# Attention and experts on one core: the sixth exponential tile's sum moved to VectorE, the denominators and one maximum pair moved up on TensorE

## The diff under test

GpSimd's `sums` stops one tile earlier, and VectorE adds the sixth tile (`last_sum`) ahead of `invert`. GpSimd waits for that addition before its next instruction. The denominators' product stands behind the third value tile instead of behind the fifth. The third maximum pair stands directly behind the second, ahead of the third score tile. The last unit, whose `SUM` holds two tiles only, keeps its sum on GpSimd.

```diff
-        def sums(u, par, split=True, tiles=KT):
+        def sums(u, par, split=True, tiles=KT - 1, whole=False):
             s, pr = SUM[par], PR[par]
             if split:
+                if not isinstance(u, int) or u > 0:
+                    pool.wait_ge(sum_done, u)
                 weights_low(u + 2)
             pool.wait_ge(exp_done, u * STU + 2)
-            nc.gpsimd.tensor_tensor(s[:, :, :], pr[:, 0], pr[:, 1], ALU.add).then_inc(sum_step if tiles > 2 else sum_done, 1)
+            nc.gpsimd.tensor_tensor(s[:, :, :], pr[:, 0], pr[:, 1], ALU.add)\
+                .then_inc(sum_done if whole and tiles == 2 else sum_step, 1)
             for t in range(2, tiles):
                 pool.wait_ge(exp_done, u * STU + t + 1)
                 pool.wait_ge(sum_step, u * (KT - 2) + t - 1)
                 nc.gpsimd.tensor_tensor(s[:, :, :], s[:, :, :], pr[:, t], ALU.add)\
-                    .then_inc(sum_step if t < tiles - 1 else sum_done, 1)
+                    .then_inc(sum_done if whole and t == tiles - 1 else sum_step, 1)
...
-        sums(UNITS - 1, 1, split=False, tiles=LAST_SUMS)
+        sums(UNITS - 1, 1, split=False, tiles=LAST_SUMS, whole=True)
...
+        def last_sum(u, par):
+            dve.wait_ge(exp_done, u * STU + STU)
+            dve.wait_ge(sum_step, (u + 1) * (KT - 2))
+            nc.vector.tensor_tensor(SUM[par][:, :, :], SUM[par][:, :, :], PR[par][:, KT - 1], ALU.add).then_inc(sum_done, 1)
...
             if prev:
+                last_sum(u - 1, other)
                 invert(u - 1)
                 norm_out(u - 1)
...
         token_norm(0)
+        last_sum(UNITS - 2, 0)
         invert(UNITS - 2)
         norm_out(UNITS - 2)
...
-        FIRST_J, LAST_J = range(KT - 1), range(KT - 1, KT)
+        FIRST_J, LAST_J = range(KT // 2), range(KT // 2, KT)
...
             max_scores(u + 1, other, 1)
+            next_max(u + 1, other, (2,))
             score_tile(u, par, 2)
-            next_max(u + 1, other, (2, 3))
+            next_max(u + 1, other, (3,))
             score_tile(u, par, 3)
```

## The computation

```python
# x (2, 512, 128), context (2, 154, 128), 16 heads of 64, 16 experts of 64, top 4 of 2 groups of 4
lat = layernorm(layernorm(x)) ; ctx = layernorm(context)          # with gains and offsets
q = (lat @ Wq) * 64 ** -0.5 ;  k, v = concat([ctx, lat]) @ Wk, @ Wv   # 666 keys
alphas = softmax(q k^T - max)                                      # per batch and head
x = x + (alphas @ v) @ Wo
n = layernorm(x)
y = sum_e comb[t, e] * (silu(n w1_e) * (n w3_e)) w2_e              # comb from sigmoid gates
x = x + y + (silu(n ws1) * (n ws3)) ws2
```

## Baseline

| | us |
|---|---|
| median of three runs | 382.39 |
| the profiled execution: its time, its span | 382.06, 380.3 |
| TensorE busy in the span | 352.9 (93%) |
| VectorE, ScalarE, GpSimd busy | 257.5, 177.6, 209.2 |
| one steady unit, from GpSimd's first sum to the next | 18.32 |
| busy in that unit: TensorE, VectorE, ScalarE, GpSimd | 18.19, 12.61, 9.17, 12.58 |
| VectorE's inversion waits for the denominators' product, over 60.0 to 300.0 | 60.5 in 13 times |

### One profiled run, no edit

How to read it: one execution, slowest core, us unless ns; L and a number is a source line. 1 busy time by engine, 2 the same in 40 slices (tenths; PEclk the granted TensorE clock), 3 DMA queues, 4 the chain that set the end, 5 groups by cost and what they waited for, 6 DMA issues and landing times.

```text
span 380.3 us, 5938 instructions
## 1 busy us (share of the span) xinstructions
PE 352.9 (93%) x2113; PEld 212.3 (56%) x2113; DVE 257.5 (68%) x440; ACT 177.6 (47%) x223; POOL 209.2 (55%) x124
## 2 busy tenths in 40 slices
PE   0679999999999999999999999999999987999976
PEld 0357474747474756565665656574747453366542
DVE  5897885858484948576676758585858662368564
ACT  2258382827272736354554546363626473047330
POOL 3357979858494949494949494858566511000000
PEclk9999999999999999999999999999999989899999
DMA  6600000000000000000000000000000002500060
GB/s 146 207 25 16 7 16 14 23 22 9 21 7 20 14 16 14 16 14 14 16 14 14 15 14 16 16 11 14 0 14 2 7 2 78 155 0 2 31 218 31
DMA packets 13690, 12.22 MB, mean 32 GB/s; under 512 B 2260, under 2 KB 10952, under 8 KB 13672
## 3 DMA queue, kind: packets, MB, share of 16 engines
q1 hardware_dynamic: 13384, 11.92, 10.5%
q10 hardware_dynamic: 288, 0.07, 0.1%
HBM read 11.39 MB, written 0.59 MB: 31 GB/s over the span
## 4 chain that ended last, share of the span: by engine, by line
PE 85%; ACT 6%; DVE 5%; issue 1%; DMA 1%; POOL 1%; DVEq 0%
PE psS L972 21%; PE psX L982 21%; PE psX L946 6%; PE psS L939 5%; ACT PR L418 5%; PE psS L916 4%; PE psX L992 3%; PE psX L1011 3%; PE psX L903 2%; PE psS L921 2%; PE psX L905 2%; PE psX L904 2%; PE psS L982 2%; PE psX L960 2%; PE psS L923 1%
## 5 line engine op out<-in xcount | busy, mean ns | idle before, releaser
L352 POOL TENSOR_TENSOR SUM<-SUM,PR 128x1024 f32<-128x1024 f32 x60 | 142.4, 2373 | 5.5
L644 DVE TENSOR_REDUCE nm<-psX 128x2 f32<-128x672 f32 x128 | 104.6, 853 | 15.7 <-PE psX L946 14.4
L347 POOL TENSOR_TENSOR SUM<-PR 128x1024 f32<-128x1024 f32 x16 | 38.4, 2399 | 84.2 <-ACT PR L418 72.1
L982 PE MATMUL psX<-PR,V 128*64 128x512 f32 x360 | 83.2, 596 | 0.0
L418 ACT ACTIVATE PR<-psS,kbias 128x1024 f32<-128x1024 f32 x32 | 33.9, 1113 | 93.0 <-PE psS L972 93.0
L418 ACT ACTIVATE PR<-psS 128x1024 f32<-128x1024 f32 x64 | 65.7, 1027 | 13.3 <-PE psS L972 12.3
L624 DVE STREAM_TRANSPOSE dturn<-psX 128x512 f32<-128x512 f32 x15 | 10.8, 717 | 63.2 <-PE psX L992 63.2
L982 PEld LDWEIGHTS psX<-PR,V 128*64 128x64 f32 x360 | 24.6, 137 | 45.2 <-issue 45.2
L972 PE MATMUL psS<-QH,KH 64*128 64x512 f32 x192 | 40.6, 419 | 3.5 <-ACT PR L418 1.5
L946 PE MATMUL psX<-KH,QH 64*128 64x336 f32 x256 | 40.9, 354 | 2.6 <-DVE nm L644 1.1
L946 PEld LDWEIGHTS psX<-KH,QH 64*128 64x128 f32 x256 | 23.9, 184 | 27.1 <-issue 13.2
(11 more groups left out here) (181 smaller groups left out, 484.7 us busy)
## 6 DMA issues: line engine op xcount, KB each, us to landing
PR<-comb_rows SPq DMA_DIRECT2D x32, 128.0 KB, 3.0
wqk<-in_wqkv SPq DMA_DIRECT2D x16, 128.0 KB, 2.1
wv<-in_wqkv SPq DMA_DIRECT2D x16, 64.0 KB, 1.8
wop<-in_wo SPq DMA_DIRECT2D x16, 64.0 KB, 1.8
w1s<-in_w SPq DMA_DIRECT2D x1, 544.0 KB, 5.7
w3s<-in_w SPq DMA_DIRECT2D x1, 544.0 KB, 7.3
x_tok<-in_xt SPq DMA_DIRECT2D x2, 256.0 KB, 4.7
acc<-in_xT SPq DMA_DIRECT2D x1, 512.0 KB, 7.9
```

The lines of the kernel that those rows point to most:

```text
L347: nc.gpsimd.tensor_tensor(s[:, :, :], pr[:, 0], pr[:, 1], ALU.add).then_inc(sum_step if tiles > 2 else sum_done, 1)
L352: nc.gpsimd.tensor_tensor(s[:, :, :], s[:, :, :], pr[:, t], ALU.add)\
L644: nc.vector.tensor_reduce(nm2[:, n // 2, n % 2, :], psX[n % 2][:, :].rearrange("p (h n) -> p h n", h=2)[:, :, 0:HALF], AX.X, ALU.max, nega ...
L982: last = nc.tensor.matmul(value_bank(u)[cols, :], V[par][:, j, cols], PR[par][:, j, h, :], start=j == 0, stop=j == KT - 1)
```

## Expected

TensorE, busy 353 of 380 us, was taken to bound the kernel where the change acts. 382.4 + 0.8 (steady units) + 2.4 (last units) = 385.6, less a little for gaps filled outside the loop: 385.3 us, range 382.6 to 387.8.

## On the chip

New time over old: 1.0301, so slower.

The changed kernel takes 393.39 us (391.74 to 393.43, 4 runs) against 382.94 us (380.42 to 383.57, 4 runs) beside it: a ratio of 1.0301 (1.0234 to 1.0367). The forecast was 385.3 us, with a range of 382.6 to 387.8. The execution that left the trace has a span of 389.9 us, 9.6 us more than before.

A forecast was written before the change was run, and what follows sets the result against it.

The forecast's parts named there:

- The length of the steady unit: Attention loop: the closed chain through GpSimd, VectorE and TensorE takes 18.38 us a unit; loss at the denominators about 0.06 us.
- What the third maximum pair and the earlier maxima let TensorE gain: Steady units: filled gap and maxima 0.9 us earlier could put TensorE 0.3 us ahead, but it waits that at the denominators.
- thirteen units, +0.8 us: Attention loop: the steady unit's loss taken over thirteen units, about +0.8 us in all.
- The last unit: Kernel's last units: VectorE's sum follows token normalisation, TensorE stands from 299.0 to 301.7, and the turn back comes 2.4 us later.
- such a drop: Behind TensorE's stand in the last units: a clock drop like the one at 307.7 would add about 1 us.
- The end: From the turn back on: gate, last exponentials and expert stage hang on it, so its +2.4 us carries to the end.
- The counter-case: Steady units: VectorE's sum is done before TensorE arrives, 13 units keep 0.3 us each, 3.9 us outweighing the end: 380.9 us.

## Looking back

### Why the forecast was wrong

**The main cause is the second and third unit, which the forecast did not look at.** It priced one steady unit (the repeating part of the attention), multiplied by thirteen and came to +0.8 us. But between GpSimd's sums of the first units stand two instructions that split the expert weights, 2.5 us each, and with one sum less each began exactly when VectorE was to work. VectorE's instructions with both inputs in SBUF stood until GpSimd's ended: a 160-column product took 2.60 us instead of 0.31 and pushed the new sum back, and one unit later the sum itself took 3.49 us instead of 1.23. TensorE stood 3.32 and 2.40 us ahead of the denominators, and these units came out 3.31 and 4.20 us longer, 7.5 us of the 9.6 us between the two traces (1.7 us of it a lower clock behind the second wait, see below). With GpSimd's splits alone put behind VectorE's sum, 386.8 us were measured instead of 393.4, and both VectorE sums took 1.22 us. The Trainium skill (SBUF — State Buffer, "Who interferes with whom") says that a VectorE instruction with two SBUF inputs contends with a GpSimd instruction that reads SBUF. The trace agrees, with 3.49 us against 1.23. The trace of the kernel before showed it too, where it held the denominators up nowhere: a 160-column VectorE instruction beside GpSimd's fifth sum took 2.37 us instead of 0.33, and a 128x8 one took 0.17 us once and 1.75 us or more in fifteen units.

**The length of the steady unit was forecast rightly.** The new chain (four sums on GpSimd, VectorE's sum, the denominators, three value tiles, two score tiles, back to GpSimd) was put at 18.38 us; the trace has 18.36. VectorE's sum was put at 1.2 us and took 1.23; TensorE's wait ahead of the denominators was put at 0.06 us and was 0.18. What the third maximum pair and the earlier maxima let TensorE gain was waited off at the denominators, as said. In a kernel with the early and the last units put right and the denominators one value tile later, this wait was gone: a unit took 18.18 us, and the eleven middle units 1.6 us less than with the denominators behind the third tile. So TensorE's gain was 0.14 us a unit (18.32 less 18.18) where the forecast allowed it 0.3. The step from one unit's length to "thirteen units, +0.8 us" was the wrong one: the eleven in the middle gave +0.12 us together, as they had averaged 18.35 us before and not the 18.32 of the one looked at, and the first two unit lengths were not steady ones.

**The last unit: the wait was right, its consequence mis-sized.** The forecast said that VectorE takes the sum up behind the token normalisation, that TensorE stands 2.7 us from the issue of its last value instruction, and that it comes 2.4 us later to the transposition of the normalised tokens, on which the end of the kernel hangs. Counted in the same way it stood 2.60 us (306.33 to 308.93). But the transposition came 4.13 us later, because behind the wait twelve value instructions took 4.47 us instead of 2.77: the granted clock had fallen to the lower of its two levels, 1.2 instead of 2.4 GHz (0.50 from 310.80 to 313.40). The forecast had named such a drop, sized it at 1 us and left it out of the sum. The drop that it took for its model, behind a 1.3 us wait in the kernel before, was itself nearer 1.5 us: eight pairs of score products took 3.43 us there from 307.74, and 1.96 us from 303.31. The same 1.70 us was lost behind the wait in the third unit, and is in the 4.20 us above. With the old order put back in the last unit alone, the stretch from GpSimd's first sum of the last but one unit to the transposition took 14.45 us instead of 18.57; on top of the moved splits this brought 386.8 us down to 382.6 us.

**The end was taken as unchanged and was 1.9 us shorter.** From the transposition on the work is the same, so this is put down to chance between executions and not to the change; the kernel before itself spread from 378.2 to 383.8 us between its executions. Before, TensorE's clock was low for most of four microseconds behind a 2.5 us wait; after, it was not, and the stretch from that wait to the end of the value products took 6.86 us instead of 8.48. The same four microseconds in the windows of the kernel before and of the changed one (busy us and counts of PE, PEld, DVE, ACT, POOL, then the granted clock, the DMA share and GB/s):

```profile
324.72:328.72 4.00, 4.00 (x12) 1.09 (x12) 1.39 (x2) 0.60 (x1) 0.00 (x0) 0.59 0.68 200
```

```profile
336.22:340.22 4.00, 4.00 (x21) 1.40 (x22) 1.39 (x2) 0.60 (x1) 0.00 (x0) 1.00 0.68 215
```

Clock 0.59 with 12 matmuls against 1.00 with 21, under the same DMA share. The last part took from 75.68 to 78.77 us over six traces of kernels that do the same work from there on: 75.7 us in three of them, 77.6 to 78.8 in the other three. Why one execution keeps the clock behind the same wait and another doesn't wasn't settled here.

**The counter-case did not come true.** It was that VectorE's sum would be done before TensorE arrives and 3.9 us be kept. The sum ended at 178.10, TensorE was there at 178.06. Nor were 3.9 us to be had: with the denominators one value tile later and the wait gone, the eleven middle units took 1.5 us less than in the kernel before.

### What to carry to other kernels

When work moves from one engine to another, walk through every place where either engine has something else beside it: the first and last turns of a loop, not its middle, held nearly all of this loss. Look in the trace for short VectorE instructions with both inputs in SBUF that last as long as a GpSimd instruction beside them. A sum given from GpSimd to VectorE lost 2.3 us here where it met GpSimd's next instruction; put that behind the sum if nothing waits for it. If a wait on TensorE is forecast, price the slower clock behind it as a possible loss: here it cost 1.7 us behind waits of 2.40 and 2.41 us, and nothing behind others of 2.44 and 3.32 us.

### What the runs showed of the hardware

- Waiting for the other engine counts as busy: VectorE's sum of 128x1024 took 1.22 us alone and 3.49 us behind a GpSimd instruction of 2.48 us that had begun 0.08 us before it. It goes both ways: GpSimd's 128x672 difference took 2.59 us where it began during that sum, and 1.64 us before the change.
- The clock's reply to the same wait differs between executions: behind the 3.3 us wait of the second unit the unit's clock was 1.00 in one trace and 0.86 in another, and the unit 21.43 and 24.37 us long. Behind the 2.4 us wait of the third unit it was the other of the two traces that lost: twelve value instructions took 4.47 us in the first and 2.77 us in the second. The Trainium skill (TensorE: Matmul & The Clock Gate, "What's actually happening") knows two states, 1.2 and 2.4 GHz. The trace agrees: the granted clock was 1.00 ahead of the wait in the last unit and 0.50 from 310.80 to 313.40 behind it.
